# The next batch's scores ahead of the fourth group's transposes of P, in TensorE's order

### What does this kernel compute?

```python
# Q = layernorm(x), K = V = ctx; x: (32, 128, 128), ctx: (32, 120, 128)
scores = einsum('bhqd,bhkd->bhqk', q, k) / sqrt(8)
scores = where(mask == 0, -inf, scores)
attn = softmax(scores, axis=-1)
out = einsum('bhqk,bhkd->bhqd', attn, v) ... @ Wo.T + bo
x = x + tanh(g_xattn) * out
# experts: top 2 of 8, D_FF = 512
h = relu(einsum('td,edf->etf', layernorm(x), w1) + b1)
y = einsum('etf,efd->etd', h, w2) + b2
x = x + tanh(g_ffn) * einsum('te,etd->td', combine_w, y)
```

### What was edited?

In each round that has a next batch, `scores(k + 1)` is issued in the loop's last pass, behind the fourth group's mask product and ahead of the fourth group's transposes. Before, it came behind the loop. The instructions themselves, the waits in them and the other engines' orders stay as they are.

```diff
                     pair(ks[2 * g:2 * g + 2])
                     if new:
                         add_mask(NHG * (k + 1) + g)
+                    if new and g == NHG - 1:
+                        scores(k + 1)
                     if k < B:
                         transposes(NHG * k + g)
                     if g == 1 and second:
...
                     mm(Ob[:, 0:D], bvb[:], wo_sb[:], start=True, stop=True).then_inc(bvo_ready, 1)
-                if new:
-                    scores(k + 1)
                 if k == OPEN:
```

### Where does the old version spend its time?

One profiled execution on the slowest core, in us unless ns is written; L12 is line 12 of the kernel. 1 busy time (PEld: TensorE's weight loads), 2 busy tenths in 40 slices (PEclk: granted clock), 3 DMA queues, 4 the chain that ended last, 5 costly groups with the idle time before them and its releaser, 6 DMA issues.

```text
span 428.0 us, 12221 instructions
## 1 busy us (share of the span) xinstructions
PE 385.6 (90%) x4245; PEld 311.8 (73%) x4245; DVE 293.0 (68%) x1075; ACT 267.9 (63%) x828; POOL 256.9 (60%) x280
## 2 busy tenths in 40 slices
PE   2989999999999999999999999898999999999500
PEld 1556776877687777768777768887999999999500
DVE  4787887888788898888898987735752333333177
ACT  2367877878788887878778683323444445544254
POOL 5354536547879699698794455444677777645500
PEclk9999999999999999999999999989999999999955
DMA  3999999952000000000000186556869888885198
GB/s 83 232 266 412 412 412 395 232 109 58 21 27 15 23 20 14 28 15 16 28 16 20 35 248 220 163 164 178 224 181 294 243 295 275 288 277 181 37 311 278
DMA packets 47194, 72.20 MB, mean 169 GB/s; under 512 B 7974, under 2 KB 31662, under 8 KB 47134
## 3 DMA queue, kind: packets, MB, share of 16 engines
q1 hardware_dynamic: 42813, 62.44, 47.5%
q0 software_dynamic: 4320, 8.99, 5.9%
HBM read 41.94 MB, written 34.20 MB: 178 GB/s over the span
## 4 chain that ended last, share of the span: by engine, by line
PE 77%; DVE 9%; ACT 6%; DMA 3%; issue 3%; SPq 1%; POOL 1%; POOLq 0%; DVEq 0%; ACTq 0%
PE S L790 14%; PE S L670 7%; PE T L772 7%; PE U L772 7%; PE S L681 7%; PE O L702 6%; PE T L689 5%; PE U L689 5%; PE O L710 5%; ACT P L862 5%; DMA yg<-res 2%; PE S L796 2%; PE E L662 2%; DVE nmax L1158 1%; PE E L651 1%
## 5 line engine op out<-in xcount | busy, mean ns | idle before, releaser
L862 ACT ACTIVATE P<-S,nmax 128x120 f32<-128x120 f32 x512 | 137.1, 411 | 41.8 <-DVE nmax L1158 41.8
L1016 POOL DMA_INDIRECT zs<-z,posu x64 | 64.6, 1010 | 58.2 <-PE O L710 24.4
L1158 DVE TENSOR_REDUCE nmax<-S 128x4 f32<-128x480 f32 x128 | 75.2, 650 | 19.8 <-PE S L681 15.2
L1027 POOL DMA_INDIRECT res<-yo,dpos x71 | 68.0, 958 | 32.5 <-DVE yo L1343 17.8
L790 PEld LDWEIGHTS S<-wbuf,H 128*128 128x128 f32 x568 | 74.3, 193 | 3.4 <-issue 0.2
L790 PE MATMUL S<-wbuf,H 128*128 128x128 f32 x568 | 75.3, 277 | 0.0
L670 PE MATMUL S<-mb_r,I_r 128*128 128x480 f32 x128 | 63.7, 499 | 3.7 <-ACT P L862 2.6
L906 ACT ACTIVATE H<-T,wbuf 128x256 f32<-128x256 f32 (+1 forms) x82 | 31.7, 445 | 41.0 <-PE T L772 41.0
L906 ACT ACTIVATE H<-U,wbuf 128x256 f32<-128x256 f32 (+1 forms) x78 | 30.5, 449 | 38.5 <-PE U L772 38.4
L977 POOL TENSOR_SCALAR z<-X,mv,rstd 128x128 f32<-128x128 f32 x56 | 44.1, 793 | 10.3 <-PE O L710 7.1
L989 POOL TENSOR_SCALAR Kb<-Kt,hm 128x480 f32<-128x480 f32 x28 | 41.4, 1487 | 13.0 <-PE O L745 6.3
(11 more groups left out here) (174 smaller groups left out, 628.9 us busy)
## 6 DMA issues: line engine op xcount, KB each, us to landing
wbuf<-wpk SPq DMA_DIRECT2D x40, 578.0 KB, 4.5
zs<-zero SPq DMA_DIRECT2D x1, 17952.0 KB, 61.6
yg<-res SPq DMA_DIRECT2D x16, 256.0 KB, 4.2
zin<-zs SPq DMA_DIRECT2D x31, 132.0 KB, 4.3
wpk<-in_w SPq DMA_DIRECT2D x1, 2048.0 KB, 57.9
wpk<-in_w SPq DMA_DIRECT2D x8, 256.0 KB, 8.2
out<-X SPq DMA_DIRECT2D x16, 128.0 KB, 3.5
ctx_sb<-in_ctx SPq DMA_DIRECT2D x1, 1440.0 KB, 16.5
```

What stands on the lines that cost most here:

```text
L862: ins = nc.scalar.activation(P[:, n % 4, j, :], a[:, j * LK:(j + 1) * LK], ACT.Exp, bias=nmax[:, n % 4, j:j + 1])
L1016: nc.gpsimd.indirect_dma_start(out=zs, out_offset=bass.IndirectOffsetOnAxis(ap=posu[:, F, k, i:i + 1], axis=0), in_=z2[:, F % 2, i, :], in ...
L1027: nc.gpsimd.indirect_dma_start(out=res, out_offset=bass.IndirectOffsetOnAxis(ap=dpos[:, n % NDP, h:h + 1], axis=0), in_=yo[:, n % NYO, h, ...
L1158: v.tensor_reduce(nmax[:, n % 4, :], Sb[n % NHG][:, 0:HG * LK].rearrange("p (j k) -> p j k", j=HG), AX_X, ALU.max, negate=True).then_inc(m ...
```

### How long did it take before?

| what | value |
|---|---|
| median of 3 runs | 429.69 us |
| span of the profiled execution | 428.0 us |
| TensorE busy | 385.6 us (90%) |
| VectorE busy | 293.0 us (68%) |
| ScalarE busy | 267.9 us (63%) |
| TensorE's share of the chain that ended last | 77% |
| mask products (L670): busy, idle before them | 63.7 us, 3.7 us, of which 2.6 us wait for the exponentials |
| scores (L681): busy, idle before them | 35.7 us, 0.0 us |

### Faster or slower?

Change in run time: +0.87%.

The changed kernel takes 434.19 us (median of 9 runs, 431.8 to 438.55), the kernel before 429.69 us (9 runs beside them). The ratio is 1.0087, with a 95% interval of 1.0057 to 1.0116: slower by about 0.0087 x 429.69 = 3.7 us. In the lines, PE is TensorE, PEld its weight loads, DVE VectorE, ACT ScalarE and POOL GpSimd; the granted clock is TensorE's, and 1.00 is 2.4 GHz.

The account below looks back on a forecast made before the run. TensorE was taken to bound attention, with ScalarE almost tied. A gain of 0.8 us through ScalarE's loop and about 1 us of exposed copy, much of it hidden, nearly cancel: 429.2 us, within 426.5 to 432.0.

Parts of the forecast that it names:

- TensorE bounds attention, and its own sum of work doesn't change: Attention: TensorE is busy for 90% of the span; the swap removes and adds no instruction, so its sum stays.
- The loop through ScalarE gets 0.05 us shorter: Next exponentials: start 0.66 us after the same moment instead of 0.71, winning 0.8 us over 16 rounds where ScalarE binds.
- A short entry covers 0.59 of the 0.66 us that the copy needs, so 0.07 us is exposed: Ahead of the products with V: behind transposes of z, TensorE waits some 0.07 us for ScalarE's copy.
- Half of the rounds, and much of it hidden in the wait on ScalarE: Exposed copy wait: occurs in half of the rounds, about 1 us in all, much hidden in TensorE's wait on ScalarE.
- All rounds alike: Attention: gain and loss were counted from rounds like one of 7.32 us, with no separate term for the first round.
- The way to slower that the prediction named: Short-entry rounds: exposed copy delays TensorE and exponentials, 0.3 us in each of 16, 4.8 us; slower by over 1%: chance 0.08.

### Why was the prediction wrong?

The forecast was 429.2 us (426.5 to 432.0), no change over 1%; measured were 434.19 us, 0.87% slower. The change did stay within 1%, but it is clear of noise, and the time lies above the range.

**The main cause: TensorE waits for ScalarE's copy of the fourth group's transposed P ahead of the products with V.** With the swap the transposes end last, so their copy starts last, and only the next round's first entry lies between. From 44 to 275 us the waits ahead of these products went from one of 0.4 us to 15 of 5.3 us in all. With the swap kept and only the waits for the third and fourth group's copies put just ahead of those groups' products, the kernel was back at a ratio of 1.0002 (0.9956 to 1.0048) from 1.0087. In a kernel whose first round was mended too (last step below), the same edit took the ratio from 1.0064 to 0.9942, about 1.2% or 5.2 us. The swap in the rounds in front of short or missing entries alone cost 0.63%; in front of long entries alone it gave 0.9965 (0.9928 to 1.0003); in the first four rounds alone it cost 0.57%. These three, -0.35, 0.63 and 0.57%, add up to 0.85%, about the measured 0.87%, though each is known only to about 0.4 points.

Step by step:

- *TensorE bounds attention, and its own sum of work doesn't change.* This held: rounds with a long entry changed by only 0.06 to 0.07 us.
- *The loop through ScalarE gets 0.05 us shorter.* It did: from the start of the swapped pair to the next exponentials 2.16 us became 2.11. That the size came out is luck. The pair grew from 1.46 to 1.60 us on the chain, and the exponentials start about 0.5 us behind its end, where the forecast had 0.66; the two deviations cancel.
- *A short entry covers 0.59 of the 0.66 us that the copy needs, so 0.07 us is exposed.* This is the step that failed, in size: the mechanism was right, and the term measured 0.35 us a round, five times as much. In the new order the entry takes 0.43 to 0.44 us, not 0.59. The first piece behind the scores pays for a weight load that isn't hidden: the load engine idles 0.70 us ahead of it, and four transposes take 0.58 in place of 0.44 us on the chain. Before, the entry paid; now the transposes pay, ahead of the copy's start, and the cover shrinks by about the same 0.14 us. The copy needs 0.58 us and the hand-overs ahead of it and behind it about 0.15, where the forecast had 0.08, which leaves about 0.28 us of wait, and the products behind it lose another 0.07 us of overlap with the piece before. The Trainium skill, page "TensorEngine Tiling (Array Packing)", section "Key Properties", says that a change of tiling mode drains TensorE; the trace agrees, as the scores are tiles of 32 rows, the transposes use the whole array, and their load starts only at 134.19, as the scores (133.17 and 1.09 us) end. That by itself costs nothing new, since it only changed places.
- *Half of the rounds, and much of it hidden in the wait on ScalarE.* The wait on ScalarE that was to hide it was only 0.11 to 0.15 us a round (the fourth mask product took 0.33 to 0.37 us on the chain, and 0.22 once there was no wait). So 0.35 - 0.15 = 0.20 us is left, and the round went from 7.32 to 7.52 and 7.55 us. Rounds that open with no entry, or with a very short one, were left out of the count: three of them expose 0.49 to 0.72 us each.
- *All rounds alike.* The forecast looked at steady rounds only. In the first round, TensorE also makes a small product of biases that VectorE needs ahead of its next row maxima. The swap put it behind the scores. With the swap in the first four rounds alone the kernel was 0.57% slower (0.10% to 1.04%): the row maxima started 4.79 us behind the start of their scores in place of 2.97, TensorE waited 2.03 in place of 0.82 us, and then the granted clock fell to 0.63 and 0.68 between 30 and 40 us. With the swap in all rounds and this product ahead of the scores it was 2.97 us again, the wait was 0.43 us and the clock stayed at 1.00. What that is worth in time is not shown: the ratio went from 1.0087 to 1.0064, with overlapping intervals, and with the later waits from 1.0002 to 0.9942, with intervals that overlap too.

The way to slower that the prediction named, an exposed copy of 0.3 us in each of 16 rounds and 434.5 us, is what happened in the rounds, with the opening's loss on top and the gain in the other rounds against it. That its 434.5 us lies so close to the 434.19 measured is in part luck: the wait came in 12 rounds of 0.28 us and three longer ones, and the opening was not in that sum.

With both losses taken away, the swap is a gain: 426.85 us, ratio 0.9942 (0.9908 to 0.9976). Four rounds take 29.68 us where they took 29.85, so about 0.17 x 8 = 1.4 us of these 2.5 us are seen in the rounds; the rest was not traced to rows, and part of it may be the clock: five of this kernel's ten executions had a mean granted clock of 0.973 or 0.974, of the 19 of the kernel before beside it one. Neither the later wait nor the earlier bias product was tried without the swap; for the wait there is little to win there, as the kernel before has only one of 0.4 us ahead of these products.

Left open is how often the clock falls. It fell in the opening of all three profiled kernels that had the bias product behind the scores, and in none of the other five. Of the nine timed executions of the kernel with the swap in its first four rounds, eight had a mean granted clock of 0.965 or less; of the 30 of the kernel before beside it, 12 had. Of the nine of the changed kernel only three had, which is no more than the kernel before. The mean doesn't say where in the kernel the clock was low, so it is not shown that the fall in the opening, seen in the longest of its executions, is part of its median of 434.19 us.

### What carries over to other kernels?

When two pieces of work change places on the busiest engine, its sum stays, so look at who consumes the piece that now ends last, and at what is left to cover that consumer's latency; measure the cover in the new order, since here the 0.14 us of an unhidden weight load moved to whatever stood behind the scores. A wait for all parts of a batch can often be split: waiting for each part just ahead of its use turned this swap from a loss of 0.87% into no change, and with the first round mended into a gain of 0.58%. A loop's first pass may hold extra work that another engine waits for, so look at it separately.

### What was unexpected of the hardware?

- The piece that follows the scores, which are tiles of 32 rows, pays 0.14 to 0.19 us: four transposes took 0.58 us on the chain in place of 0.44, the V entry 1.06 in place of 0.87, with the load engine idle for 0.70 us ahead of them.
- A wait on TensorE cost more than its own length here: behind 0.28 us of it, 32 small products took 1.08 us on the chain where they take 1.01 without it.
- A wait of TensorE that grew from 0.82 to 2.03 us, with 2.97 us of work in place of about 4.1 in the 5 us stretch around it, was followed by a granted clock of 0.59 to 0.73 for some 10 us in all three profiles that have it; scores went from 1.09 to 1.99 us there.
